# Node blocks of 126 in 128 rows: edge attributes and their weights ride in the two free rows of the mixing matmul

## What was changed

A block now holds 126 nodes (`BR`); its rows 126 and 127 are free. In `xr` they hold the two rows of `We`, in `hot` the two attributes of each edge in fp32, so that one fp32 matmul per tile gives `xr[dst] + ee`. The matmul with `eaT` and `We12`, both tensors and their splitting into parts are gone. A node's row number is now its number plus twice its block; the block is found by a multiplication with 1/126 and rounding, where it was a shift by 7. The table of blocks that the engines read into registers is laid in rows of 20 words, one for each turn: the 8 before it and the 10 of the turn. Waits on values from the store lists mask them with 8191.

```diff
+BR = P - 2
+HALF_LESS = 0.5 - 0.5 / BR
+ROUND = 1.5 * 2.0 ** 23
+TAB_BACK, TAB_ROW = 8, 20
+STEP_BITS = 8191
@@ blocks_on
     def load(first, n, turn):
+        back = n - U if n > U else n if isinstance(turn, int) and turn == TURNS else 0
         _, values = nc.values_load_multi_w_load_instructions(
-            m.tab[0:1, bass.ds(first, n)], engines=[engine], min_val=0, max_val=NB,
+            m.tab[0:1, bass.ds(turn * TAB_ROW + TAB_BACK - back, n)], engines=[engine], min_val=0, max_val=NB,
@@ step_list, VectorE, for each of three parts
-                high = t["high"].rearrange("p (s e) -> p s e", s=4)
-                link(nc.vector.tensor_scalar(high, src, 7, None, ALU.logical_shift_right))
-                link(nc.vector.scalar_tensor_tensor(src.bitcast(F32), high, float(P), src, ALU.mult, ALU.subtract))
-                link(nc.vector.scalar_tensor_tensor(dst.bitcast(F32), dst, float(NB), high, ALU.mult, ALU.add))
+                ends, blocks = t["raw"][:, 4 * g:4 * g + 4, 0:2, :], t["blocks"]
+                dst_block, src_block = blocks[:, :, 0, :], blocks[:, :, 1, :]
+                link(nc.vector.tensor_scalar(blocks, ends, 1.0 / BR, HALF_LESS, ALU.mult, ALU.subtract))
+                link(nc.vector.tensor_scalar(blocks, blocks, ROUND, None, ALU.add))
+                link(nc.vector.tensor_scalar(blocks, blocks, ROUND, None, ALU.subtract))
+                nc.vector.scalar_tensor_tensor(src.bitcast(F32), src_block, float(BR), src, ALU.mult, ALU.subtract)
+                link(nc.vector.scalar_tensor_tensor(dst.bitcast(F32), dst, float(NB), src_block, ALU.mult, ALU.add))
+                link(nc.vector.scalar_tensor_tensor(dst.bitcast(F32), dst_block, float((P - BR) * NB), dst.bitcast(F32),
+                                                    ALU.mult, ALU.add))
@@ build_matrices
-                sp.wait_ge(done, steps)
+                sp.wait_ge(done, steps & STEP_BITS)
...
-                        pe.wait_ge(stored[q], of[q])
+                        pe.wait_ge(stored[q], of[q] & STEP_BITS)
@@ gatv2_loop, load
-                sp.dma_start(m.eaT[r][0:KE, :], m.g_eaT[bass.ds(t, 1), :, :].rearrange("a k n -> (a k) n")
+                sp.dma_start(m.hot[r][BR:P, :, :], m.g_ea[bass.ds(t, 1), :, :].rearrange("a k (j e) -> (a k) j e", j=T)
                              ).then_inc(arrived[r], 16)
@@ gatv2_loop, place and mask: the same three activations on rows 0 to 125
-                nc.scalar.activation(m.hot[r], m.locrow[r][:, :].rearrange("p (j e) -> p j e", j=T), ACT.Relu, scale=-1.0,
-                                     bias=m.one[:, 0:1]).then_inc(placed, 1)
+                nc.scalar.activation(m.hot[r][0:BR, :, :], locrow.rearrange("p (j e) -> p j e", j=T), ACT.Relu, scale=-1.0,
+                                     bias=m.one[0:BR, 0:1]).then_inc(placed, 1)
...
@@ gatv2_loop, mix
                 for j in range(T):
-                    e = slice(j * P, (j + 1) * P)
-                    nc.tensor.matmul(zb[q][:, j, :], m.hot[r][:, j, :], blk(m.xr, b, 0, D), start=True, stop=False)
-                    mm = nc.tensor.matmul(zb[q][:, j, :], m.eaT[r][:, e], m.We12[c][:, :], start=False, stop=True)
+                    mm = nc.tensor.matmul(zb[q][:, j, :], m.hot[r][:, j, :], blk(m.xr, b, 0, D), start=True, stop=True)
                 mm.then_inc(mixed, 1)
@@ gatv2_nodes
+            sp.dma_start(m.xr[BR:P, 0:NB, 0:D], mid(a[f"L1_gnn_We{c}"], NB)).then_inc(weights, 16)
+            sp.wait_ge(weights, 16)
...
-                nc.scalar.copy(m.xr[:, b, 0:D], out[:, D:2 * D]).then_inc(taken, 1)
+                nc.scalar.copy(m.xr[0:BR, b, 0:D], out[0:BR, D:2 * D]).then_inc(taken, 1)
```

More of the change, by code:

```diff
@@ L43 @@
 EPS = 1e-5
-WE_PARTS = [(0, 6), (6, 10), (10, 12)]
-KE = 12
 CHUNKS = 5
@@ L178 @@
     pass
[L181 to L186, removed]
 def constants(nc, m, a):
@@ L192, in constants @@
         loaded, made, step = st.sem("loaded"), st.sem("made"), st.sem("step")
-        replicated, split = st.sem("replicated"), st.sem("split")
-        we_rep, we_rest, we_part = we_staging(m)
         @block.sync
@@ L204, in _ @@
                 sp.dma_start(m.list["ends"][:, 2:4], ends_of[:, :, WIN - 1]).then_inc(loaded, 16)
-            for c in (1, 2):
-                for q in range(KE // 2):
-                    sp.dma_start(we_rep[c][2 * q:2 * q + 2, :], a[f"L1_gnn_We{c}"]).then_inc(replicated, 16)
             sp.wait_ge(loaded, 16 * 3)
@@ L228, in _ @@
                     nc.vector.tensor_copy(m.ident_bf[:, :], m.ident[:, :]),
-                    nc.vector.tensor_scalar(m.real[:, :], m.icol[:, :], float(N - (NB - 1) * P), 1.0 / N,
+                    nc.vector.tensor_scalar(m.real[:, 0:1], m.icol[:, :], float(BR), 1.0 / N, ALU.is_lt, ALU.mult),
+                    nc.vector.tensor_scalar(m.real[:, 1:2], m.icol[:, :], float(N - (NB - 1) * BR), 1.0 / N,
                                             ALU.is_lt, ALU.mult),
-                    nc.vector.memset(m.mean_w[:, 0, :], 1.0 / N),
                     nc.vector.memset(m.zero_bf[:, :], 0.0),
@@ L238, in _ @@
                     nc.vector.memset(m.adst3[:, :, :], 0.0),
[L239 to L242, removed]
+                    nc.vector.memset(m.parts[:, :], 0.0)):
                 ins.then_inc(step, 1)
@@ L250, in _ @@
             dve.wait_ge(step, count)
-            nc.vector.tensor_copy(m.mean_w[:, 1, :], m.real[:, 0:1].to_broadcast([P, P])).then_inc(step, 1)
+            for q in (0, 1):
+                nc.vector.tensor_copy(m.mean_w[:, q, :], m.real[:, q:q + 1].to_broadcast([P, P])).then_inc(step, 1)
             nc.vector.tensor_copy(m.tilesel[:, :, :], last(m.of_tile[:, :], P)).then_inc(step, 1)
             nc.vector.tensor_copy(m.edgesel[:, :, :], last(m.of_edge[:, :], P)).then_inc(step, 1)
[L255 to L265, removed]
 LN_HALVES = [(0, NB // 2 + 2), (NB // 2 + 2, NB)]
@@ L350, in step_room @@
          "subrow": raw.bitcast(F32)[:, n * EDGE_WORDS * P:n * EDGE_WORDS * P + STEPS],
-         "high": m.prob[:, :, :].rearrange("p a c -> p (a c)").bitcast(I32)[:, 0:4 * P],
+         "blocks": m.prob[:, :, :].rearrange("p a c -> p (a c)").rearrange("p (s q e) -> p s q e", s=4, q=2),
          "kept": raw.bitcast(F32)[:, 0:HELD * AW].rearrange("p (s c) -> p s c", c=AW),
@@ L376, in step_list @@
         loaded, step, spread, w_known = (st.sem(k) for k in ("loaded", "step", "spread", "w_known"))
-        stacked, group_ends, group_spread, listed, picked, laid = (
-            st.sem(k) for k in ("stacked", "group_ends", "group_spread", "listed", "picked", "laid"))
+        group_ends, group_spread, listed, picked, laid = (
+            st.sem(k) for k in ("group_ends", "group_spread", "listed", "picked", "laid"))
         ln_stats, ln_step, ln_root, ln_normed = (st.sem(k) for k in ("ln_stats", "ln_step", "ln_root", "ln_normed"))
-        we_part = we_staging(m)[2]
         sb, ps = m.list, m.ps[7]
@@ L399, in _ @@
             sp.dma_start(m.x[:, :, :], a["x"].rearrange("(b p) c -> p b c", p=P)).then_inc(loaded, 16)
-            for c in (1, 2):
-                for s, (lo, hi) in enumerate(WE_PARTS):
-                    sp.dma_start(m.We12[c][lo:hi, :], we_part[c][s][lo:hi, :]).then_inc(stacked, 16)
             with nc.allow_non_contiguous_dma(reason="lists of single numbers"):
@@ L419, in _ @@
             sp.wait_ge(laid, 16 * 2)
-            sp.dma_start(m.tab[0:1, 0:NG], m.block_of[0:NG].rearrange("(a g) -> a g", a=1)).then_inc(read, 16)
-            sp.wait_ge(read, 16 * 4)
-            sp.wait_ge(stacked, 16 * 2 * len(WE_PARTS))
+            by_turn = m.block_of[0:NG].rearrange("(a i u) -> a i u", a=1, u=U)
+            tab = m.tab[:, :].rearrange("a (i u) -> a i u", u=TAB_ROW)
+            sp.dma_start(tab[:, 0:TURNS, TAB_BACK:TAB_BACK + U], by_turn).then_inc(read, 16)
+            sp.dma_start(tab[:, 1:TURNS + 1, 0:TAB_BACK], by_turn[:, :, U - TAB_BACK:U]).then_inc(read, 16)
+            sp.wait_ge(read, 16 * 5)
         @block.gpsimd
@@ L432, in _ @@
         def _(pe):
-            pe.wait_ge(step, 5)
+            pe.wait_ge(step, 9)
             for j in range(7):
@@ L456, in _ @@
             act.wait_ge(picked, 1)
-            act.wait_ge(stacked, 16 * 2 * len(WE_PARTS))
             norm_rows(nc, m, act, ln_step, ln_root, ln_normed, 4)
@@ L473, in _ @@
             f = t["ends_f"][:, :]
-            link(nc.vector.tensor_scalar(f, t["ends"][:, :], 1.0 / SUB, 0.4, ALU.mult, ALU.subtract))
+            link(nc.vector.tensor_scalar(f, t["ends"][:, :], 1.0 / BR, HALF_LESS, ALU.mult, ALU.subtract))
+            link(nc.vector.tensor_scalar(f, f, ROUND, None, ALU.add))
+            link(nc.vector.tensor_scalar(f, f, ROUND, 2.0, ALU.subtract, ALU.mult))
+            link(nc.vector.tensor_tensor(f, f, t["ends"][:, :], ALU.add))
+            link(nc.vector.tensor_scalar(f, f, 1.0 / SUB, 0.4, ALU.mult, ALU.subtract))
             link(nc.vector.tensor_scalar(f, f, 2.0 ** 23, None, ALU.add))
@@ L503, in _ @@
```

(87 more changed lines are left out.)

## What the kernel has to compute

```python
def _gatv2(x, src, dst, eattr, Wl, Wr, We, att, b, n):
    xl = x @ Wl
    xr = x @ Wr
    ee = eattr @ We                                   # eattr: 2 numbers per edge
    xj = xl[src]
    h = leaky_relu(xj + xr[dst] + ee, SLOPE)
    logits = h @ att
    m = segment_max(logits, dst, n)
    ex = exp(logits - m[dst])
    denom = segment_sum(ex, dst, n)
    alpha = ex / denom[dst]
    return segment_sum(xj * alpha[:, None], dst, n) + b
```

## Where the time went without the edit

| | |
|---|---|
| time, median of 3 runs | 5435.96 us (5432.42 to 5442.14) |
| span of the profiled execution | 6476.5 us |
| busy, TensorE matmul | 4962.1 us (77%) |
| busy, VectorE | 4612.1 us (71%) |
| busy, ScalarE | 3308.1 us (51%) |
| busy, GpSimd | 3157.0 us (49%) |
| mean granted TensorE clock | 0.948 |

### One profiled run, no edit

One profiled execution on the slowest core, in us unless ns is written; L12 is line 12 of the kernel. 1 busy time (PEld: TensorE's weight loads), 2 busy tenths in 40 slices (PEclk: granted clock), 3 DMA queues, 4 the chain that ended last, 5 costly groups with the idle time before them and its releaser, 6 DMA issues. The chain is left out here.

```text
span 6476.5 us, 112764 instructions
## 1 busy us (share of the span) xinstructions
PE 4962.1 (77%) x28202; PEld 3616.4 (56%) x28559; DVE 4612.1 (71%) x17132; ACT 3308.1 (51%) x8567; POOL 3157.0 (49%) x3441
## 2 busy tenths in 40 slices
PE   4999999957777877784777777778377666667799
PEld 2444446835555655562656555556255555555588
DVE  8999993446777777775777677777477777777721
ACT  5888882025555555542555555555255555555520
POOL 2444446625555555532555555563255555555400
PEclk9999999979999999997999999999699999999999
DMA  2233347834444444422444444442233333333264
GB/s 57 62 90 103 114 119 262 308 96 99 105 103 106 105 106 106 107 64 64 104 102 105 104 102 105 105 107 66 65 98 100 101 101 102 101 100 101 74 161 115
DMA packets 606518, 695.46 MB, mean 107 GB/s; under 512 B 243043, under 2 KB 512656, under 8 KB 599802
## 3 DMA queue, kind: packets, MB, share of 16 engines
q0 software_dynamic: 128832, 362.75, 22.4%
q1 hardware_dynamic: 477370, 329.75, 18.5%
HBM read 589.91 MB, written 102.19 MB: 107 GB/s over the span
## 5 line engine op out<-in xcount | busy, mean ns | idle before, releaser
L982 POOL DMA_INDIRECT gath<-table,src_col x880 | 845.4, 961 | 892.0 <-issue 623.6
L982 POOL DMA_INDIRECT h<-table,src_col x880 | 840.7, 955 | 584.4 <-issue 584.4
L1121 PE MATMUL psum<-xr 128*128 x3520 | 1040.5, 398 | 36.1 <-ACT xr L1083 18.8
L1070 ACT CAST rows<-psum 128x128 bf16<-128x128 f32 x440 | 116.7, 265 | 1200.9 <-remote 762.6
L705 DVE SCALAR_TENSOR_TENSOR xr<-xr,gath,psum 128x259 f32<-128x259 f32 x1440 | 685.8, 476 | 27.1 <-PE psum L689 5.7
L1206 POOL DMA_INDIRECT gath<-table,src_col x440 | 423.3, 962 | 498.6 <-issue 335.1
L1121 PEld LDWEIGHTS psum<-xr 128*128 128x128 f32 x3520 | 550.5, 197 | 203.0 <-issue 54.3
L1007 DVE TENSOR_REDUCE seen<-psum 128x1 f32<-128x512 f32 x440 | 303.6, 690 | 496.2 <-PE psum L1132 357.4
L1001 DVE SCALAR_TENSOR_TENSOR zs<-zs,mean 128x256 f32<-128x256 f32 x1760 | 649.6, 423 | 0.0
L1206 POOL DMA_INDIRECT h<-table,src_col x440 | 421.9, 959 | 298.8 <-issue 298.8
L1122 PE MATMUL psum<-We,eaT 128*128 128x256 bf16 x1760 | 489.4, 278 | 0.0
(11 more groups left out here) (330 smaller groups left out, 11867.1 us busy)
## 6 DMA issues: line engine op xcount, KB each, us to landing
locrow<-g_locb SPq DMA_DIRECT2D x660, 128.0 KB
pairs<-xr SPq DMA_DIRECT2D x640, 115.5 KB
xr<-pairs SPq DMA_DIRECT2D x13, 1716.0 KB
gath<-table,src_col POOLq DMA_INDIRECT x1320
h<-table,src_col POOLq DMA_INDIRECT x1320
xr<-pairs SPq DMA_DIRECT2D x25, 832.0 KB
acc<-pairs SPq DMA_DIRECT2D x12, 1716.0 KB
xr<-pairs SPq DMA_DIRECT2D x13, 1584.0 KB
```

What stands on the lines that cost most here:

```text
L982: pool.indirect_dma_start(m.gath[r][:, j, :], None, table, bass.IndirectOffsetOnAxis(m.src_col[r][:, j:j + 1], 0)).then_inc(gathered[r], 16)
L1121: nc.tensor.matmul(zb[q][:, j, :], m.hot[r][:, j, :], blk(m.xr, b, 0, D), start=True, stop=False)
```

## Expected

TensorE was taken to bound the two edge loops, VectorE next: 5436 - 114 + 10 = 5332 us, a little less for rough stretches, so 5320 us; 8 in 10 between 5200 and 5430.

## Timing with the edit

New time over old: 1.0042, so close to no change.

The changed kernel takes 5459.75 us (median of 5, 5452.50 to 5468.14), the kernel before 5436.21 us (median of 5, 5432.42 to 5442.14). The ratio is 1.0042, 95% interval 1.003 to 1.0054: slower by 0.4%, where a gain of 116 us was forecast.

What follows compares the result with a forecast made beforehand.

Steps and rivals of the forecast that it cites:

- TensorE sets the pace, with VectorE close behind: In the attention layers' two edge loops TensorE paces at 4.99 us per group; VectorE needs about 4.73, GpSimd 5.0.
- VectorE is next at 4.73, so 0.26 us lies on the path: In smooth stretches of the edge loops, TensorE falls to about 3.9 us per group; 440 x 0.26 = 114 us gained.
- the strongest way to the other side: GpSimd's 5.0 us per group holds the edge loops, nothing gained, list work added: 5446 us; slower by over 0.2%: 0.07.
- 10 us of list work: While the step lists are made, three more passes over 1024 elements at 1.22 us each, for three parts: about 10 us.
- 279 ns, four times per group, 1.1 us: Taking out the attribute matmul L1122 in the edge loops frees 1.1 us of TensorE per group, 490 us over 440 groups.
- The timed pace lies between 5.0 and 5.7 us per group, so more than 114 us may come back: In rougher stretches of the edge loops VectorE waits 0.9 us each for shown logits, so a gain above 114 us is possible.
- Masked waits and table rows: nothing: The register work of the masked waits and of table rows of 20 words was taken as costing nothing.

## Afterwards

### Why the prediction was wrong

**The main cause.** The change frees TensorE in two loops where GpSimd needs the same time. Four gathers per group at 1.25 us from one to the next are 5.0 us. With the masked waits alone in it the kernel before ran its loops at 5.05 us per group, held by GpSimd, which issued its gathers without a wait, and by TensorE, which needed 5.07 us when one gather was left out. With the bf16 matmul alone taken out of the kernel before (masked waits in it) the time was 5468.8 us, with it in 5448.9. With only three of four gathers per group the changed kernel took 5253.6 us and the kernel before 5446.1: 192 us between these two, some 17 us of it in the third layer; in the loops a group took 4.67 us in place of 5.07. The work taken from TensorE is real, and nothing of it can be had while GpSimd issues four gathers.

**What made it slower, not only no faster.** Two things. In the edge loops the gathers got longer: once GpSimd alone sets the pace, one gather per group comes to lie beside VectorE's dot passes and takes 1.11 us in place of 0.95, so a group takes 5.14 us. That is 440 x 0.09 = 40 us by the pace. The traces agree: from the start of the first gather to that of the last the two loops take 2218.1 us with the masks alone and 2260.5 us in the changed kernel, 42.4 us more, and what the 1760 gathers take beyond 0.947 us each sums up to 17.6 and to 60.0 us, again 42.4 us more. In the spans of the two loops' stages 30.6 us of it are left (1193.6 + 1340.1 against 1181.8 + 1321.3). With one of the four dot passes left the long gathers vanished and the changed kernel fell from 5459.8 to 5398.1 us. It does not take the missing matmul to get there: with the matmul kept, the table rows of 20 words added to the masked waits lengthened the same two stages by 23.3 us. Second, masking the waits on loaded values alone cost 12 us (5448.9 against 5436.6), 7 to 12 us of it in the building of the pair matrices. Against both stand 17.5 us gained in the third layer, where no matmul was changed; a kernel that had only the masks and the table rows gained 19.3 us in it. Together, 12.3 + 30.6 - 17.5 = 25 us, where 24 us were measured.

**"TensorE sets the pace, with VectorE close behind": half right.** The profile of before gave 4.99 us per group for TensorE, 4 x 1.26 = 5.04 for GpSimd and 4.73 for VectorE, and the prediction wrote all three down, GpSimd's as 5.0. GpSimd set the pace no less than TensorE.

**"VectorE is next at 4.73, so 0.26 us lies on the path": this is the step that failed.** Next in line is the slowest engine that the change leaves alone, and that was GpSimd at 5.0, not VectorE at 4.73. By the prediction's own rows there was nothing to gain. That GpSimd holds the loop was named as the strongest way to the other side, at 5446 us, but the chances for no change and for slower were 0.08 and 0.07; it deserved most of the weight. Even so 5446 us rested on 10 us of list work that came to 3 us, and the measured 5459.75 us came of the masks and the longer gathers, which the prediction had at nothing.

**"279 ns, four times per group, 1.1 us": too large.** In the timeline of the kernel with masks the fp32 matmul of the next tile starts 0.11 us after the bf16 one:

```profile
1800.43 0.27 PE L1123 MATMUL psum<-We,eaT 128*128 128x256 bf16 x1
1800.54 0.60 PE L1122 MATMUL psum<-xr 128*128 x2
```

So one costs TensorE 0.11 us, a group gains 4 x 0.11 = 0.44 us, and 440 groups some 190 us and not 490; with three gathers per group the step from 5.07 to 4.67 us shows 0.40. The 0.27 us is how long one takes from its start to its end, most of it beneath the next. The Trainium skill, "TensorE: Matmul & The Clock Gate", section "Single matmul latency", has a formula whose estimate for such a matmul is (398 + 256) / 2.4 = 272 ns; the trace agrees, with 273 ns on average. The Trainium skill, "TensorE: Matmul & The Clock Gate", section "Step-by-step: what each phase is for", says that the drain of one matmul overlaps the fill of the next; the trace agrees, with 0.11 us from start to start.

**"The timed pace lies between 5.0 and 5.7 us per group, so more than 114 us may come back": no room there.** The upper bound scaled the stalled loops of the profile before by 5436 / 6476. Profiles without the stalls show 5.05 us, at the lower end, and no waits of VectorE for the shown logits.

**"Masked waits and table rows: nothing": both wrong.** The masks cost 12 us. The rows gain 19 us in the third layer and go along with 23 us more in the two loops' stages. "About 10 us while the lists are made" was 3 us.

**On the long gathers.** The traces show which gathers are long. A dot pass takes 0.42 us. If one that began about 0.04 us or more before a gather still runs 0.13 us after the gather's start, the gather ends 0.82 us after that pass ends. In the timeline of the changed kernel a pass runs from 3105.25 to 3105.67 us, and the gather that began at 3105.34 ends at 3106.49. So it is with 104 of the 468 gathers of 1600 to 2200 us, each within 0.01 us; the other 364 take 0.947 us on average and none over 0.97. If the pass begins less than that before the gather, it is the pass that is held: it ends 0.46 us after the gather's start, and the gather keeps its 0.95 us. Over both loops this happened some 110 times in the kernel before with masked waits and 4 times in the changed one: there gather and pass more often began together, and fewer gathers were long (28 of 476 took over 1.06 us in that stretch).

The dot pass reads two operands from SBUF (`zs` and the attention row), and the gather reads its indices there. The Trainium skill, "SBUF — State Buffer", section "Who interferes with whom", states that a VectorE instruction with two SBUF inputs contends with a GpSimd instruction that reads SBUF. The trace fits it: where the two meet one of them takes longer, a long gather by 0.16 us on average. What is shown is the dependence on the dot pass that runs, not the port. Not settled: what decides in which place beside the passes a kernel's gathers come to lie.

### What to carry to other kernels

List every engine's need per round, GpSimd's issue included, and cap the gain at the slowest one that the change leaves alone; where two are level, as 4.99 and 5.0 us here, taking work from one gives nothing. Read a matmul's price from the distance to the next start (0.11 us), not from its mean duration (0.27 us). Where a GpSimd gather is the floor, what VectorE does beside it counts: here 0.16 us on one gather per group decided between "no change" and "slower".

### What the runs showed of the hardware that was not expected

- A gather of 128 rows takes GpSimd 0.947 us plus 0.30 us to the next, in the changed kernel with four dot passes as with one. Met by a 0.42 us pass of VectorE with two SBUF operands that began about 0.04 us or more earlier and still runs 0.13 us after the gather's start, it ends 0.82 us after the pass, so that it takes up to 1.2 us.
- Relieving TensorE made another engine's instructions longer: 0.958 us to 0.978 us per gather in the run without the matmul, which took 20 us more in all.
- A mask on the values that eight waits per turn of TensorE and the waits of the transfers' queue compare with cost 7 to 12 us in one stage of 44 turns, some 0.2 us per turn.
- Reading the table of blocks at the turns from rows of 20 words took the longest stop of TensorE in the third layer from 3.4 to 0.7 us.
